# Where ACT takes the absolute value of the residual row in an FFN iteration

### What is the reference?

```python
def reference(x, ...):                       # x: (8, 8192, 1024), E = 1024, F = 4096
    x = x + _layernorm(_L0_attn_ref(_layernorm(x), Wqkv, bqkv, Wo, bo))
    x = x + _layernorm(_L0_ffn_ref(_layernorm(x), w1, b1, w2, b2))
    return x

def act_quant(x):
    scale = 127.0 / jnp.clip(jnp.max(jnp.abs(x), axis=-1, keepdims=True), 1e-05)
    return jnp.clip(jnp.round(x * scale), -128.0, 127.0) / scale
def bitlinear(x, w, b):                      # weights quantized to -1, 0, 1 times a scale
    return jnp.einsum('bsd,fd->bsf', act_quant(rmsnorm(x)), weight_quant(w)) + b
def _L0_ffn_ref(x, w1, b1, w2, b2):
    return bitlinear(gelu(bitlinear(x, w1, b1)), w2, b2)
```

### What does the change do?

In an FFN iteration ACT's loop over the eight chunks held the absolute value of the residual row (`abs_z`, 128x1024) at the head of chunk 3, ahead of that chunk's GELU and of the first eviction of transposed GELU blocks. It now stands at the end of chunk 3, behind both. No other engine's program changes.

```diff
                 for c in range(8):
-                    if c == 3 and y < nt:
-                        abs_z()
                     if 0 <= b < nt:
                         s.wait_ge(SM["hE"], 8 * b + c + 1)
                         s.activation(hb[:, 512 * c:512 * c + 512], hb[:, 512 * c:512 * c + 512],
                                      ACT.Gelu).then_inc(SM["gE"], 1)
                     if 0 <= q < nt and 3 <= c < 7:
                         evac_g(q, c - 3)
+                    if c == 3 and y < nt:
+                        abs_z()
                 if y < nt:
                     evac_u(y)
```

### Where does the old version spend its time?

How to read it: one execution, slowest core, us unless ns; L and a number is a source line. 1 busy time by engine, 2 the same in 40 slices (tenths; PEclk the granted TensorE clock), 3 DMA queues, 4 the chain that set the end, 5 groups by cost and what they waited for, 6 DMA issues and landing times.

```text
span 3158.4 us, 58614 instructions; the slowest of 8 cores (3146.3 to 3158.4 us)
## 1 busy us (share of the span) xinstructions
PE 2945.8 (93%) x20482; PEld 1434.4 (45%) x20482; DVE 2379.0 (75%) x4042; ACT 1633.9 (52%) x1922; POOL 416.9 (13%) x1096
## 2 busy tenths in 40 slices
PE   4899999999717999999999999999999999999997
PEld 2444444444303444444444444444444444444443
DVE  2688888888636777777777778777777777777774
ACT  2788799998603444444444444444444444444442
POOL 3111111110001111111111111111111111111110
PEclk9999999999858999999999999999999999999999
DMA  9898777776651111111111111111111111111100
GB/s 148 198 240 234 193 214 181 211 200 171 179 158 30 41 37 34 47 37 34 48 37 34 48 37 34 48 37 34 48 37 34 47 38 34 47 38 34 45 17 27
DMA packets 283810, 268.16 MB, mean 85 GB/s; under 512 B 216064, under 2 KB 230400, under 8 KB 281088
## 3 DMA queue, kind: packets, MB, share of 16 engines
q1 hardware_dynamic: 230704, 140.08, 16.1%
q10 hardware_dynamic: 27936, 83.90, 9.1%
q0 software_dynamic: 24880, 40.42, 6.3%
HBM read 197.21 MB, written 75.50 MB: 86 GB/s over the span
## 4 chain that ended last, share of the span: by engine, by line
PE 57%; DVE 25%; issue 7%; ACT 5%; DMA 4%; DVEq 1%; POOL 0%; SPq 0%; ACTq 0%; POOLq 0%
PE pj L360 14%; PE pF L487 12%; PE pH L474 11%; PE pY L459 7%; PE pj L371 7%; DVE gq L843 5%; DVE hb L821 3%; PE pG L447 3%; DVE yb L764 2%; DVE zb L785 2%; DMA xs<-x 2%; DVE fb L775 2%; ACT gT L609 2%; DVE bnz L790 1%; DVE bny L766 1%
## 5 line engine op out<-in xcount | busy, mean ns | idle before, releaser
L474 PE MATMUL pH<-w,uT 128*128 128x512 fp8e4 x4096 | 967.6, 379 | 5.7 <-DVE hb L821 4.1
L487 PE MATMUL pF<-w,gT 128*128 128x512 fp8e4 x4096 | 965.9, 379 | 3.6 <-DVE fb L752 3.6
L626 ACT ACTIVATE hb<-hb 128x512 f32<-128x512 f32 x512 | 320.5, 626 | 1088.8 <-DVE hb L821 1088.8
L487 PEld LDWEIGHTS pF<-w,gT 128*128 128x128 bf16 x4096 | 400.5, 98 | 486.3 <-issue 4.5
L821 DVE SCALAR_TENSOR_TENSOR hb<-pH,two,b1b 128x512 f32<-128x512 f32 x512 | 380.5, 744 | 281.7 <-PE pH L474 274.8
L474 PEld LDWEIGHTS pH<-w,uT 128*128 128x128 bf16 x4096 | 390.3, 98 | 430.4 <-issue 7.8
L360 PE MATMUL pj<-tT,wq 128*128 128x512 bf16 x2048 | 479.7, 383 | 12.4 <-DVE vn L670 10.1
L826 DVE TENSOR_REDUCE gm<-hb 128x1 f32<-128x512 f32 x512 | 346.5, 677 | 16.9 <-ACT hb L626 16.9
L609 ACT ACTIVATE gT<-pG,mmag 128x1024 bf16<-128x1024 f16 x256 | 282.9, 1105 | 80.1 <-PE pG L447 80.1
L360 PEld LDWEIGHTS pj<-tT,wq 128*128 128x128 bf16 x2048 | 189.5, 98 | 225.0 <-issue 22.1
L459 PE MATMUL pY<-wo,ol 128*128 128x512 bf16 x1024 | 238.5, 387 | 19.1 <-DMA ol<-oscr 19.1
(11 more groups left out here) (97 smaller groups left out, 2867.7 us busy)
## 6 DMA issues: line engine op xcount, KB each, us to landing
wst<-w1T ACTq DMA_DIRECT2D x64, 512.0 KB, 6.8
wst<-w2T ACTq DMA_DIRECT2D x64, 512.0 KB, 6.1
xb<-x SPq DMA_DIRECT2D x64, 512.0 KB
out<-fb SPq DMA_DIRECT2D x64, 512.0 KB
xs<-x POOLq DMA_DIRECT2D x120, 256.0 KB, 6.9
vscr<-vn SPq DMA_DIRECT2D x128, 128.0 KB, 6.5
vh<-vscr SPq DMA_DIRECT2D x128, 128.0 KB, 7.0
oscr<-oT SPq DMA_DIRECT2D x16, 1024.0 KB, 9.0
```

Of the source, the lines that this page charges most:

```text
L474: ins = t.matmul(pH[:, n % 3, :], uT[b % 2][:, et, :], w1[:, et, 512 * ch:512 * ch + 512], start=(et == 0), stop=(et == 7))
L487: ins = t.matmul(pF[:, 512 * half:512 * half + 512], gT[c % 2][:, kt, :], w2[:, kt, 512 * half:512 * half + 512], start=(kt == 0), stop=(k ...
L626: s.activation(hb[:, 512 * c:512 * c + 512], hb[:, 512 * c:512 * c + 512], ACT.Gelu).then_inc(SM["gE"], 1)
```

### How fast was the old version?

| what | value |
|---|---|
| time, median of 3 runs | 3504.5 us (3399.41 to 3516.36) |
| the profiled execution's own time | 3160.0 us |
| its span, slowest core | 3158.4 us (cores: 3146.3 to 3158.4) |
| mean granted TensorE clock of that core | 0.976 |
| PE busy over the span | 2945.8 us, 93% |
| DVE busy | 2379.0 us, 75% |
| ACT busy | 1633.9 us, 52% |
| POOL busy | 416.9 us, 13% |

### What was expected?

The prediction took TensorE to bound the FFN part: 0.3 to 0.35 us less waiting in each of 64 iterations gives 19 to 22 us, so 3504.5 minus about 20 is near 3485. It predicted 3483 us, range 3375 to 3515.

### Faster or slower?

Change in run time: -0.56%.

The changed kernel took 3144.63 us (median of 7 runs, 3141.08 to 3553.6). The kernel before took 3384.92 us in the median of seven, from 3159.8 to 3516.36; three of the seven are those behind the 3504.5 us. The ratio is 0.9944 (95% interval 0.993 to 0.9958). That is about 17.7 us of 3160, or 0.28 us in each of 64 iterations.

What follows compares the result with a forecast made beforehand.

Steps and rivals of the forecast that it cites:

- The main cause: FFN, second batch of transposes: absolute value moved behind the eviction, which ends some 0.3 us earlier; 0.3 to 0.35 us saved per wait.
- the level: Starting time: 3504.5 us of the timed runs, longer than the profiled one; minus about 20 gives near 3485 us.
- the gain shrinks at the lower clock: Timed runs: TensorE must be slower there and may come too late to wait, so part of the gain can vanish.
- Nearly all of the wait goes: Second batch of transposes: TensorE waits 0.33 us for ACT's eviction in the iteration shown; 0.3 to 0.35 us of each wait goes.
- The forecast sum: FFN iterations: 0.3 to 0.35 us times 64 is 19 to 22 us, 0.6%.
- TensorE sets the time: FFN part: TensorE is busy 493.88 of 500 us at the full granted clock, with gaps of 0.41 us per iteration.
- No cost elsewhere: Moved absolute value ends 3 us before its DVE reader; GELU 4 and second eviction slip about 0.3 us, nothing new waits.
- The way to a slower kernel: FFN part: with its last gaps closed TensorE is granted a 1% lower clock, and the kernel takes about 3510 us.

### Why was the prediction right about the mechanism and the size, and wrong about the time?

**The main cause, foreseen.** In each FFN iteration TensorE's second batch of transposes needs the PSUM buffer that ACT is evicting, and the absolute value held ACT for 1.13 us just when the GELU of chunk 3 and then that eviction were due. With the absolute value behind both, ACT's eviction ended 0.30 us earlier, measured from the start of DVE's eviction of chunk 3, and the transposes started 0.30 us earlier with it; 0.3 to 0.35 us had been forecast. TensorE's idle time ahead of these transposes fell from 26.3 to 8.1 us, and the kernel took 0.9944 of its time (0.993 to 0.9958), 17.7 us less. The forecast was about 20 us.

**That this is the cause was shown by four runs.** With the absolute value computed twice in front of the eviction the four cores with a granted clock as before took 84 us more than before and the wait grew from 0.39 to 1.63 us; computed twice behind it, the kernel took 3147.68 us (0.9959 of before), with the transposes as early as in the changed kernel. With the absolute value one chunk earlier, still in front of the eviction but in ACT's idle time, the kernel took 0.9952 of the time before. With the eviction moved ahead of both the absolute value and the GELU it took 3128.62 us, 0.9899, although that GELU came 1.0 us later.

**The predicted time was wrong: the level.** The prediction took 20 us off the median of three timed executions, 3504.5 us, reasoned that TensorE must be slower there than in the profiled one, and set the range to 3375 to 3515 us, its lower end by the shortest of the three (3399.41 us). The result is 3144.63 us. The step that failed is this level: the profiled execution of the same kernel, 3160.0 us with all eight cores at a granted clock of 0.976 to 0.979, already showed that the kernel could take some 340 us less, and the range had no place for it. Of four more executions of the unchanged kernel three took 3159.8, 3161.18 and 3167.09 us. So the change makes up 17.7 us of the 360 us between 3504.5 and 3144.63, and the rest is the level. The difference of level goes with the granted clock: in the longest execution of the changed kernel, 3553.6 us, four cores stood at 0.85 and took 3543 to 3552 us, the other four at 0.98 and took 3129 to 3139. For the three executions behind the 3504.5 us no clock is on record, so that they were of this kind is inferred from their length, and what lowers the clock is open. Which level a median shows is luck: four of seven executions of the changed kernel stayed under 3150 us, and three of seven of the kernel before under 3170, which put its median at 3384.92. A range from the profiled level minus 20, near 3140, up to the timed ones would have held the result. Whether the gain shrinks at the lower clock, as the prediction allowed, was not tested.

**"Nearly all of the wait goes" was too much.** The prediction took the wait of 0.33 us for all there was to win and the shown end of the matmuls ahead (2014.35) for the earliest start of the transposes. Transposes that wait for nothing start 1.73 us after the start of that group, 0.16 us before its shown end. The delayed ones started 2.22 us after it before the change and 1.92 us after it with it, so 0.30 us of 0.49 was recovered and 0.19 stays, although the page shows hardly any idle time. The run with the eviction ahead of both the absolute value and the GELU took these too: 1.73 us start to start, and 16 us less than the changed kernel. Over some 45 iterations each the medians bear this out: 2.23, 1.92 and 1.73 us, with 33.81, 33.51 and 33.31 us for an iteration. The forecast sum came out near the measured one because it counted how far the eviction moves, and not how much there was to win.

**"TensorE sets the time" was only nearly true.** It was busy 98.8% of the time, yet the chain that ended last ran 25% on DVE and 5% on ACT: each iteration came back to TensorE through the residual row on DVE, the absolute value, the GELU and the eviction on ACT, a way about half a microsecond longer than TensorE's own work (33.81 us an iteration, against 33.31 where no batch came late). After the change these shares are 7% and 1%. They overstate what was cured: with no idle time shown the chain stays on TensorE, and the second batch still came more than 1.8 us behind its matmuls in 46 of 48 iterations.

**No cost elsewhere, as forecast.** The absolute value ends 2.8 us before DVE starts on it, and the evictions after it have slack: even with 1.2 us more put in front of the second one, the next transposes started on time.

**The way to a slower kernel, refuted.** The strongest way to a slower kernel was, for the prediction, that TensorE with its gaps closed would be granted a lower clock. The granted clock in the FFN window stayed 1.00 (2.4 GHz) with 498.17 of 500 us busy, and in the run with the eviction first with 900.00 of 900.

### What carries over to other kernels?

On an engine that runs in order, put the instruction that releases a buffer for the bottleneck ahead of work whose reader comes microseconds later: here the same 1.2 us of ACT cost 1.2 us per iteration ahead of the eviction and next to nothing behind it (3 us in 64 iterations, within the intervals). When a group of matmuls is delayed, compare its distance, start to start, from the group ahead with that of the same pair where nothing waits, because the idle time shows only a part. When timed runs are 11% longer than the profiled execution of the same kernel, let the forecast's range hold both levels, or look at the granted clock of each core before choosing one.

### What did the runs show of the hardware?

- TensorE's idle time understates a delay. The delayed batch lost 0.49 us with 0.33 us shown idle, and after the change 0.19 us with none shown. Where transposes wait, their weight load starts 0.03 us ahead of them (2014.65 and 2014.68); where they don't, 0.22 us (2027.41 in the timeline of the run with the eviction first, for a start at 2027.63). The Trainium skill, page "Perfetto Trace Analysis", section "Tensor Engine Instruction (MATMUL, LD_WEIGHTS)", says that the end of a TensorE instruction is estimated and not observed, and that weight loads can be pulled ahead of matmuls in flight. The traces agree: a group is shown with 1.89 us where the next one starts 1.73 us after it.
- Consecutive instructions of ACT overlap: the absolute value is shown until 2013.02 (2011.89 and 1.13), and the GELU behind it starts at 2012.93, 0.09 us before. The Trainium skill, page "ScalarE: Activation LUTs", section "What ACT_TABLE_LOAD costs", gives about 93 ns for this, and this case's trace agrees.
